# A gated cross-attention and expert block on one core: twelve batches of the schedule in a hardware loop, and some pieces of the schedule moved

## The chip, the cores and the metric

The kernel runs on one core of one Trainium2 chip. Its time is the device time of one execution in microseconds (us), as a median of several runs; the time before is 1717.5 us (three runs, 1715.63 to 1717.73). TensorE is called PE in the profile's rows (its weight loads PEld), VectorE DVE, ScalarE ACT, GpSimd POOL and SyncE, which only issues DMAs here, SP.

## The reference

Sixteen batches of 224 rows of 512 numbers attend to 750 context rows each, with 16 heads of 32 and a sigmoid in place of the softmax; a gated feed-forward of 8 experts follows, each over two batches (448 rows) with 2048 hidden units.

```python
def _L0_xattn_ref(query, key, value, Wq, Wk, Wv, Wo):
    q = (query @ Wq.T).reshape(B, L, H, D) * scale
    k = (key @ Wk.T).reshape(B, -1, H, D)
    v = (value @ Wv.T).reshape(B, -1, H, D)
    scores = jax.nn.sigmoid(jnp.einsum('blhd,bshd->bhls', q, k))
    o = jnp.einsum('bhls,bshd->blhd', scores, v).reshape(B, L, E)
    return o @ Wo.T
...
x = x + jnp.tanh(g_xattn[0]) * _L0_xattn_ref(_layernorm(x, axis=-1), ctx_1024, ctx_1024, ...)
x = x + jnp.tanh(g_ffn[0]) * _L0_ffn_ref(_layernorm(x, axis=-1), L0_ffn_w1, L0_ffn_b1, ...)
```

The expert is `gelu(tokens @ w1 + b1) @ w2 + b2`.

## The kernel before

Each engine has its own instruction stream, written out by hand, and semaphores tie the streams together. Every stream runs `body(b)` for b = -1 to 16 (`batches`), then eight experts (`experts`). In `batches` all bodies are unrolled by Python; in `experts` the experts 2 to 6 are a hardware loop (`Fori`) and 0, 1 and 7 are unrolled.

A body has 12 steps. On TensorE a step is `scores(b, s)` (8 matmuls: 128 rows of keys against the queries, into the four scores banks), at steps 0 and 6 also `heads` (96 small matmuls, probabilities times values), and then the fills that the list of the body names for this step. A fill is one product of 12 matmuls (three terms of a high/low split, four slices of the 512) or a small transpose, into one of three `fill_ps` banks used in turn. K and V fills make keys and values, Q queries, O the output projection, S transposes layer-norm statistics, U transposes the finished rows. ScalarE evacuates each fill, VectorE subtracts to get the low half, GpSimd stores K and Q to DRAM, SP gathers them back into another layout (`gather_k`, `gather_q`) two steps ahead of the scores that read them. Inside a step ScalarE runs in this order: the sigmoid of the step, the fills of the step as they come (`leave`, `leave_v`), and after them `ctx_hi`; VectorE likewise: its part of each fill, then `ctx_lo`, then statistics (`bn_x`, `bn_x1`), `x_norm`, `x_lo`, `moments`.

The names that the change touches:

- `CTX_SPLITS = {5: 0, 6: 1, 7: 2}` says at the end of which step the next batch's context chunks 0, 1, 2 are split into a high part (ScalarE, `ctx_hi`, L781) and a low part (VectorE, `ctx_lo`, L949). A K fill of the first three of a batch (`mt == 0`) waits on TensorE for its chunk. In the usual list `FILL` the first K fills of the next batch are K6 (chunk 0, step 7), K7 (chunk 1, step 8) and K8 (chunk 2, step 9). Step 8 holds K7 and, last, V0; step 9 begins with `scores` and then K8:

```python
c, mt = step_of(i) % 3, step_of(i) // 3
if mt == 0:
    pe.wait_ge(s_ctx_lo, 3 * n + c + 1)
```

- `FILL_FIRST`, `FILL_0`, `FILL_LAST` are the lists of bodies -1, 0 and 15. S1 stands for the layer-norm statistics of batch 1: VectorE computes them (`bn_x(1)`, `moments`, 13 dependent small operations), TensorE transposes them, they go through DRAM and come back broadcast (`load_xT`), `x_norm(1)` applies them in place, ScalarE makes the high half (L863), VectorE the low half (`x_lo`, L1018), and fill Q0 waits for it.
- Body 15: SP has in its queue at step 5 `load_w1(0, 1)`, the first expert weights that go into the space of `k_stage`. It waits for all K stores, and the gathers of steps 8 to 11 stand behind it. The last K fill is K5, at step 7.
- `HIDDEN_AT` names in which steps of body 15 half products of the first expert's hidden layer (6 matmuls each) are done.

Of the kernel before, what the change touches and what calls it, by code (L numbers as in the profile page):

```python
# [36 lines left out]
def flamingo_block(nc, io, scr, out):  # L37

    B, L, D = io["x"].shape
    KT = D // P  # L40
    S = 3 * io["ctxT"].shape[3] // KT
# [7 lines left out]
    E, C, _, _ = io["w1"].shape  # L49
# [19 lines left out]
    FILL_FIRST = [(0, "K", 6), (1, "T", 0), (1, "T", 1), (2, "Q", 0), (3, "Q", 1), (4, "K", 7), (5, "K", 8), (6, "K", 9),  # L69
                  (7, "V", 0), (8, "K", 10), (9, "K", 11), (9, "S", 1)]  # L70
    FILL_0 = [(0, "Q", 6), (0, "Q", 7), (1, "K", 0), (1, "V", 7), (2, "K", 1), (2, "V", 2), (3, "K", 2),
              (3, "V", 3), (4, "K", 3), (4, "V", 4), (5, "V", 5)] + [f for f in FILL if f[0] > 5]
    FILL_LAST = [(0, "K", 0), (0, "K", 1), (1, "K", 2), (1, "O", 0), (1, "V", 2), (2, "K", 3), (2, "V", 3),
                 (3, "K", 4), (3, "V", 4), (4, "V", 5), (5, "O", 1), (7, "K", 5), (8, "S", 0), (9, "U", 0), (10, "U", 1)]
    K_FIRST = {i: n + 1 for n, i in enumerate(i for _, k, i in FILL_FIRST if k == "K")}
    BANK = {(k, i): g % 3 for g, (_, k, i) in enumerate(FILL)}
    BANK_FIRST = {(k, i): g % 3 for g, (_, k, i) in enumerate(FILL_FIRST)}
    BANK_0 = {(k, i): g % 3 for g, (_, k, i) in enumerate(FILL_0)}
    BANK_BESIDE = {(k, i): g % 3 for g, (_, k, i) in enumerate(FILL_LAST)} | {("K", 5): 2, ("S", 0): 2, ("U", 0): 2, ("U", 1): 2}
    BANK_LAST = {("O", 0): 0, ("O", 1): 1, ("U", 0): 2, ("U", 1): 3, ("S", 0): 0}  # L80


# [2 lines left out]
    TURNS = {("T", 0): 24, ("Q", 0): 15}  # L85
    CTX_HI = {1: 2}
    CTX_LO = {1: 1, 2: 2}
    CTX_SPLITS = {5: 0, 6: 1, 7: 2}


    HIDDEN_AT = {8: [(0, 0, 0), (0, 0, 1)], 9: [(0, 1, 0)], 10: [(0, 1, 1)], 11: [(1, 0, 0)], 12: [(1, 0, 1)]}

    def known(b, value):
        return isinstance(b, int) and b == value

    def fills(b):
# [3 lines left out]
        if known(b, 0):  # L100
            return FILL_0
        if known(b, B - 1):
            return FILL_LAST
        if known(b, B):
# [6 lines left out]
    def bank_of(b, kind, i):  # L111
        if known(b, 0):
            return BANK_0[kind, i]
        if known(b, B - 1):
            return BANK_BESIDE[kind, i]
        return (BANK_FIRST if known(b, -1) else BANK)[kind, i]
# [21 lines left out]
    def attends(b):  # L138
        return not isinstance(b, int) or 0 <= b < B

    def follows(b):

        return not isinstance(b, int) or b > 0

    def prepares(b, ahead=1):

        return not isinstance(b, int) or b + ahead < B
# [10 lines left out]
    def alone(eng, sem_, value):  # L158

        at(eng, sem_, value)  # L160
        own(eng)

    def batches(eng, body):

        body(-1, -1, 1)
        body(0, 0, 0)
        body(1, 0, 1)
        for h in range(1, (B - 2) // 2):
            body(2 * h, h, 0)
            body(2 * h + 1, h, 1)  # L170
        body(B - 2, (B - 2) // 2, 0)
        body(B - 1, (B - 2) // 2, 1)
        body(B, B // 2, 0)
# [9 lines left out]
    with ExitStack() as ctx:  # L183
# [133 lines left out]
        def _(sp):  # L317
# [30 lines left out]
            def body(b, h, par):  # L348
                nh, npar = (h, 1) if par == 0 else (h + 1, 0)
                for s in range(STEPS):  # L350
                    if s + 2 < STEPS and attends(b):
                        gather_k(b, s + 2)
                    if s + 2 >= STEPS and prepares(b):
                        gather_k(b + 1, s + 2 - STEPS)
                    if attends(b) and s in (0, 3, 6):
                        gather_q(b, s // 3 + 1)
                    if prepares(b) and s == 10:
                        gather_q(b + 1, 0)
                    if known(b, B - 1) and s == 0:
                        expert_start()  # L360
                    if known(b, B - 1) and s == 5:
                        load_w1(0, 1)
                    if attends(b) and prepares(b) and s in (1, 2, 6):
                        load_ctx(b + 1, nh, npar, {1: 0, 2: 1, 6: 2}[s])
                    if known(b, -1) and s == 4:

                        alone(sp, full["T"], 2)
                        load_x(x_res[:], 1, s_x_in)
                    if s == 4 and attends(b) and prepares(b, 2):

                        alone(sp, full["U"], 2 * b)
                        alone(sp, s_bn[1], 2 * b)
                        alone(sp, s_bn[0], 2 * (b + 2))
                        load_x(x_res[:], b + 2, s_x_in)
                    if s == (11 if known(b, B - 1) else 7) and attends(b):

                        alone(sp, full["U"], 2 * b)
                        alone(sp, s_bn[1], 2 * b)
                        if prepares(b, 2):
                            alone(sp, s_bn[0], 2 * (b + 3))  # L380
                        load_x(x_res[:], b, s_xr_in)
                    if s == 11 and prepares(b, 2):
                        load_xT(b + 2)

            def load_xT(n):
# [389 lines left out]
        def _(act):  # L775
# [69 lines left out]
            def body(b, h, par):  # L845
                nh, npar = (h, 1) if par == 0 else (h + 1, 0)
                for s in range(STEPS):
                    if attends(b):
                        sigmoid(b, s)
                    if s == 0 and follows(b):  # L850
                        o_hi(b - 1, 1)
                    if s == VISIT and attends(b):
                        o_hi(b, 0)
                    for kind, i in fills_at(b, s):
                        if kind == "V":
                            leave_v(b, par, i)
                        else:
                            leave(b, kind, i)
                    if s == 1 and attends(b) and prepares(b):
                        act.wait_ge(s_x_norm, b + 1)  # L860

                        act.wait_ge(full["Q"], KT * (b + 1))
                        nc.scalar.copy(xnT[:, HI], x_t).then_inc(s_x_hi, 1)  # L863
                    if known(b, -1):
                        for n in W_HI.get(s, ()):
                            w_hi(n)
                        if s in CTX_HI:
                            ctx_hi(0, 0, 0, CTX_HI[s])
                        if s == 11:
                            act.wait_ge(s_g_in, 32)  # L870
                            nc.scalar.activation(gate[:], g_in[:], ACT.Tanh).then_inc(s_gate, 1)
                    elif s in CTX_SPLITS and attends(b) and prepares(b):
                        ctx_hi(b + 1, nh, npar, CTX_SPLITS[s])
                    if known(b, B - 1):
                        if s == 3:
                            xt_hi(0)
                        if s == 5:
                            e_hi(0, 1, 0)
                        if s == 8:
                            e_hi(0, 1, 1)  # L880
                        if s == 11:
                            gelu(0, 0)
                    if known(b, B) and s == 2:
                        e_hi(0, 1, 2)
                        e_hi(0, 2, 0)
                    if known(b, B) and s == 10:
                        e_hi(0, 2, 1)
                        gelu(0, 1)
# [57 lines left out]
        def _(dve):  # L946
# [50 lines left out]
            def moments(b, i=0):  # L997

                k = nth("S", b, i)
                at(dve, full["S"], k - 1)  # L1000
                new = [(0, b + 2)] if prepares(b, 2) else []
                new += [(1, b - 1)] if follows(b) else []
                for which, n in new:
                    aggr(which, n)
                rsqrt(k, *new)
# [46 lines left out]
            def body(b, h, par):  # L1052
                nh, npar = (h, 1) if par == 0 else (h + 1, 0)
                for s in range(STEPS):
# [6 lines left out]
                    if known(b, -1):  # L1061
                        for n in W_LO.get(s, ()):
                            w_lo(n)
                        if s in CTX_LO:
                            ctx_lo(0, 0, CTX_LO[s])
                    elif s in CTX_SPLITS and attends(b) and prepares(b):
                        ctx_lo(b + 1, npar, CTX_SPLITS[s])
                    if known(b, -1) and s == 8:
                        bn_x(1)
                        moments(b, 1)  # L1070
                    if s == (6 if known(b, B - 1) else 3) and follows(b):
                        bn_x1(b)
                    if s == 6 and attends(b) and prepares(b, 2):
                        bn_x(b + 2)
                    if s == 0 and attends(b) and prepares(b):
                        x_norm(b + 1)
                    if s == 1 and attends(b) and prepares(b):
                        x_lo(b + 1)
                    if s == (6 if known(b, B - 1) else 7) and (attends(b) or known(b, B)):
                        moments(b)  # L1080
# [153 lines left out]
```

## Time and profile before

| | |
|---|---|
| median of three runs | 1717.5 us (1715.63 to 1717.73) |
| the profiled execution | 1717.5 us, its span 1716.0 us, mean granted TensorE clock 0.993 |
| TensorE matmul busy | 1690.3 us, 99% of the span, 12525 matmuls |
| VectorE, ScalarE, GpSimd busy | 682.3, 777.0, 210.2 us |
| DMA | 315.53 MB, mean 184 GB/s |

The busy share of an engine counts its instructions and not the waits. A row of the timeline gives the start and the length in us, the engine and line, the operation with its output and inputs, how many alike stand behind each other, and in brackets how long the engine was idle before and what ended the idle time. The attention bodies reach from about 31 us to about 1092 us, the experts from there to the end.

### The profile page before, as it was taken

What the parts mean: (1) busy time and instruction counts of PE and PEld (TensorE: products, weight loads), DVE (VectorE), ACT (ScalarE), POOL (GpSimd) and SP (SyncE); (2) the same over time, 40 slices, a digit from 0 to 9 for tenths busy, and PEclk for the clock granted to TensorE, in tenths of its full rate; (3) what the DMA queues carried; (4) which work ended last, traced back from release to release, by engine and by line L of the source; (5) the groups of instructions that cost most, each with busy time, mean ns of one, the idle gap of its engine ahead of it and who ended that gap; (6) DMA issues with size and microseconds to landing.
All of it is one profiled execution on the core that took longest, in us unless ns stands there. A gap on an engine that the chain in (4) does not pass through costs nothing. (4 is left out here: it accounts for less than half of the span.)

```text
span 1716.0 us, 32304 instructions
## 1 busy us (share of the span) xinstructions
PE 1690.3 (99%) x12525; PEld 1510.3 (88%) x12525; DVE 682.3 (40%) x1139; ACT 777.0 (45%) x975; POOL 210.2 (12%) x303
## 2 busy tenths in 40 slices
PE   8999999999999999999999996999999999999999
PEld 7888888888888888898888885899999999999998
DVE  5323322332332232233233223355556464555554
ACT  4545555545555545455455443434333333333332
POOL 1122122122122121122121120000000000000000
PEclk9999999999999999999999998999999999999999
DMA  7887687686687686787786683545263535435351
GB/s 243 232 235 206 186 236 202 180 236 196 190 237 201 193 237 201 199 230 190 202 233 190 197 226 101 159 139 191 104 206 107 183 130 165 154 117 186 101 175 59
DMA packets 199651, 315.53 MB, mean 184 GB/s; under 512 B 25368, under 2 KB 152672, under 8 KB 199520
## 3 DMA queue, kind: packets, MB, share of 16 engines
q1 hardware_dynamic: 176176, 236.05, 49.5%
q0 software_dynamic: 23344, 77.68, 13.0%
q8 instruction: 88, 1.44, 0.4%
q14 instruction: 43, 0.35, 0.1%
HBM read 235.06 MB, written 78.58 MB: 183 GB/s over the span
## 5 line engine op out<-in xcount | busy, mean ns | idle before, releaser
L795 ACT ACTIVATE probs<-scores_ps 125x1792 f32<-125x1792 f32 x192 | 320.4, 1669 | 152.4 <-PE scores_ps L602 122.4
L756 PE MATMUL scores_ps<-ctx_hl,wK 128*128 128x448 f32 x1536 | 316.7, 362 | 0.4 <-ACT st_row L826 0.4
L756 PEld LDWEIGHTS scores_ps<-ctx_hl,wK 128*128 128x128 f32 x1536 | 288.0, 188 | 20.4 <-issue 0.6
L570 PE MATMUL fill_ps<-ctx_hl,wK 128*128 128x250 f32 x2304 | 297.9, 281 | 1.0 <-DVE wK L955 1.0
L570 PEld LDWEIGHTS fill_ps<-ctx_hl,wK 128*128 128x128 f32 x2304 | 280.0, 189 | 7.0 <-issue 5.7
L570 PE MATMUL fill_ps<-wV,ctx_hl 128*125 128x512 f32 x1152 | 281.1, 395 | 0.0
L570 PEld LDWEIGHTS fill_ps<-wV,ctx_hl 128*125 128x125 f32 x1152 | 207.9, 185 | 46.6
L736 PE MATMUL fill_ps<-wQ,wV 128*128 128x448 f32 x1152 | 245.7, 368 | 0.4 <-DVE wV L1109 0.4
L529 POOL DMA_DIRECT2D k_scr<-k_stage x192 | 139.2, 725 | 792.1 <-DVE k_stage L1037 597.5
L736 PEld LDWEIGHTS fill_ps<-wQ,wV 128*128 128x128 f32 x1152 | 217.5, 189 | 18.1 <-DVE wV L1109 0.6
L602 PEld LDWEIGHTS scores_ps<-q_st,k_st 96*125 96x125 f32 x1536 | 191.9, 190 | 30.2 <-DMA k_st<-k_scr 13.9
L602 PE MATMUL scores_ps<-q_st,k_st 96*125 96x224 f32 x1536 | 203.2, 275 | 14.2 <-DMA k_st<-k_scr 13.4
L1037 DVE TENSOR_TENSOR k_stage<-fill_ps,k_stage 128x250 fp32r<-128x250 f32 x192 | 79.9, 416 | 287.5 <-ACT k_stage L819 286.8
L619 PE MATMUL heads_ps<-probs,v_sb 125*32 125x224 f32 x3072 | 151.9, 353 | 0.0
L843 ACT COPY v_sb<-fill_ps 125x512 f32<-125x512 f32 x96 | 56.3, 586 | 195.1 <-PE fill_ps L570 195.1
L619 PEld LDWEIGHTS heads_ps<-probs,v_sb 125*32 125x32 f32 x3072 | 96.6, 110 | 45.5 <-issue 0.3
L924 ACT ACTIVATE q_stage<-fill_ps,b_sb 128x448 f32<-128x448 f32 x96 | 60.8, 635 | 143.1 <-PE fill_ps L736 143.0
L949 DVE TENSOR_TENSOR ctx_hl<-ctx_raw,ctx_hl 128x1000 fp32r<-128x1000 f32 x48 | 57.6, 1200 | 165.7 <-ACT ctx_hl L781 165.7
L1120 DVE CAST ctx_hl<-q_stage 128x896 fp32r<-128x896 f32 x64 | 40.1, 627 | 162.4 <-ACT q_stage L924 162.4
L570 PE MATMUL fill_ps<-xnT,wQ 128*128 128x224 f32 x768 | 96.6, 279 | 0.2 <-DVE wQ L955 0.2
L570 PEld LDWEIGHTS fill_ps<-xnT,wQ 128*128 128x128 f32 x768 | 91.8, 195 | 0.7 <-DVE wQ L955 0.4
L819 ACT CAST k_stage<-fill_ps 128x250 fp32r<-128x250 f32 x192 | 69.8, 363 | 41.3 <-PE fill_ps L570 41.3
(85 smaller groups left out, 1274.0 us busy)
## 6 DMA issues: line engine op xcount, KB each, us to landing
k_st<-k_scr SPq DMA_DIRECT2D x576, 125.0 KB, 3.8
v_sb<-w_in SPq DMA_DIRECT2D x94, 512.0 KB, 4.5
k_scr<-k_stage POOLq DMA_DIRECT2D x192, 250.0 KB, 4.7
ctx_raw<-ctxT_in SPq DMA_DIRECT2D x48, 500.0 KB, 5.7
q_st<-q_scr SPq DMA_DIRECT2D x192, 112.0 KB, 3.4
probs<-w_in SPq DMA_DIRECT2D x32, 512.0 KB, 3.8
x_res<-x_in SPq DMA_DIRECT2D x32, 448.0 KB, 4.3
q_scr<-q_stage POOLq DMA_DIRECT2D x64, 224.0 KB, 5.6
```

Source lines behind the costliest of these rows:

```text
L529: pool.dma_start(scr["k"][j % RING].rearrange("h p s -> p h s"), k_stage[:, j % 3].bitcast(F32)).then_inc(s_k_st[j % RING], 16)
L570: last = pe.matmul(out_, lhsT(kt, a), rhs(kt, c), start=(kt == 0 and t == 0), stop=(kt == KT - 1 and t == 2))
L602: last = pe.matmul(scores_ps[0:ST, j, t * L:(t + 1) * L], k_st3[:, r, j, t * ST:(t + 1) * ST], q_st3[:, slot, j, :], start=True, stop=True)
L619: last = pe.matmul(heads_ps[j * HD:(j + 1) * HD, cols], v_sb[0:ST, v_place(par, 2 * pair + t), mt * P + j * HD:mt * P + (j + 1) * HD], pro ...
L736: last = pe.matmul(hid_ps[bank][:, 0:T], w1[:, slot, a, kt, k * P:(k + 1) * P], xt[:, d, kt, :], start=(kt == 0 and t == 0), stop=(kt == K ...
L756: last = pe.matmul(y_ps[:, dt, 0:T], w2[:, slot, a, k, dt * P:(dt + 1) * P], hid_hl[:, slot, d, k, :], start=(c == 0 and k == 0 and t == 0 ...
L795: nc.scalar.activation(probs[0:ST, s % VISIT], scores_ps[0:ST, :, 0:2 * L], ACT.Sigmoid, scale=SCALE).then_inc(s_probs, 1)
L819: nc.scalar.copy(k_stage[:, j % 3, HI, :], ps[:, 0:SC]).then_inc(hi["K"], 1)
L843: nc.scalar.copy(v_sb[0:ST, v_place(1 - par if i < 2 else par, i % 6), :], fill_bank(b, "V", i)[0:ST, :]).then_inc(done["V"], 1)
L924: nc.scalar.activation(hid[:, k, :], hid_ps[2 * (c % 2) + k][:, 0:T], ACT.Gelu_apprx_tanh, bias=b1[:, 2 * c + k:2 * c + k + 1]).then_inc(s ...
L949: nc.vector.tensor_tensor(ctx_chunk(c, LO), ctx_raw[:, chunk_place(par, c)], ctx_chunk(c, HI).bitcast(F32), ALU.subtract).then_inc(s_ctx_l ...
L1037: nc.vector.tensor_tensor(k_stage[:, j, LO, :], ps[:, 0:SC], k_stage[:, j, HI, :].bitcast(F32), ALU.subtract).then_inc(done["K"], 1)
```

## The change

The change does the following:

1. Bodies 2 to 13 become a hardware loop of three turns with four bodies in each; b is then a register expression, and so are most semaphore values and DRAM addresses.
2. In bodies 0 to 14 context chunk 2 is split at the end of step 8 and no longer of step 7.
3. Batch 1's statistics (S1, `bn_x(1)`, `moments`) move from the end of body -1 to steps 0 and 1 of body 0; with them go `load_xT(1)` (body -1 step 11 to body 0 step 3), `x_norm(1)` (step 0 to 5) and the split of its result (step 1 to 6).
4. In body 15 O1 moves from step 5 to step 2, K5 from step 7 to step 3, `bn_x1` from step 6 to 3, and the first half product of the first expert from step 8 to 7.

```diff
-                  (7, "V", 0), (8, "K", 10), (9, "K", 11), (9, "S", 1)]
-    FILL_0 = [(0, "Q", 6), (0, "Q", 7), (1, "K", 0), (1, "V", 7), (2, "K", 1), (2, "V", 2), (3, "K", 2),
+                  (7, "V", 0), (8, "K", 10), (9, "K", 11)]
+    FILL_0 = [(0, "Q", 6), (0, "Q", 7), (1, "K", 0), (1, "S", 1), (1, "V", 7), (2, "K", 1), (2, "V", 2), (3, "K", 2),
...
-    FILL_LAST = [(0, "K", 0), (0, "K", 1), (1, "K", 2), (1, "O", 0), (1, "V", 2), (2, "K", 3), (2, "V", 3),
-                 (3, "K", 4), (3, "V", 4), (4, "V", 5), (5, "O", 1), (7, "K", 5), (8, "S", 0), (9, "U", 0), (10, "U", 1)]
+    FILL_LAST = [(0, "K", 0), (0, "K", 1), (1, "K", 2), (1, "O", 0), (1, "V", 2), (2, "K", 3), (2, "O", 1), (2, "V", 3),
+                 (3, "K", 4), (3, "V", 4), (3, "K", 5), (4, "V", 5), (8, "S", 0), (9, "U", 0), (10, "U", 1)]
...
-    CTX_SPLITS = {5: 0, 6: 1, 7: 2}
+    CTX_SPLITS = {5: 0, 6: 1, 8: 2}
-    HIDDEN_AT = {8: [(0, 0, 0), (0, 0, 1)], 9: [(0, 1, 0)], 10: [(0, 1, 1)], 11: [(1, 0, 0)], 12: [(1, 0, 1)]}
+    HIDDEN_AT = {7: [(0, 0, 0)], 8: [(0, 0, 1)], 9: [(0, 1, 0)], 10: [(0, 1, 1)], 11: [(1, 0, 0)], 12: [(1, 0, 1)]}
...
-        for h in range(1, (B - 2) // 2):
-            body(2 * h, h, 0)
-            body(2 * h + 1, h, 1)
+        with eng.Fori(0, (B - 4) // 4) as g:
+            for h in (1, 2):
+                body(4 * g + 2 * h, 2 * g + h, 0)
+                body(4 * g + 2 * h + 1, 2 * g + h, 1)
...
-                    if s == 11 and prepares(b, 2):
+                    if known(b, 0) and s == 3:
+                        load_xT(1)
+                    if s == 11 and attends(b) and prepares(b, 2):
                         load_xT(b + 2)
...
-                    if s == 1 and attends(b) and prepares(b):
+                    if s == (6 if known(b, 0) else 1) and attends(b) and prepares(b):
                         act.wait_ge(s_x_norm, b + 1)
...
-                    if known(b, -1) and s == 8:
+                    if known(b, 0) and s == 0:
                         bn_x(1)
-                        moments(b, 1)
-                    if s == (6 if known(b, B - 1) else 3) and follows(b):
+                        moments(0, 1)
+                    if s == 3 and follows(b):
                         bn_x1(b)
                     if s == 6 and attends(b) and prepares(b, 2):
                         bn_x(b + 2)
-                    if s == 0 and attends(b) and prepares(b):
+                    if s == (5 if known(b, 0) else 0) and attends(b) and prepares(b):
                         x_norm(b + 1)
-                    if s == 1 and attends(b) and prepares(b):
+                    if s == (6 if known(b, 0) else 1) and attends(b) and prepares(b):
                         x_lo(b + 1)
```

## Rows read from the trace of the kernel before

**Rows 1.** Waits of TensorE: who for whom, us in total, times, longest
```profile
PE scores_ps L602 <- DMA k_st<-k_scr: 13.4, 1, 13.4
```

**Rows 2.** Timeline of TensorE, steps 7 to 9 of a usual body
```profile
406.74 1.57 PE L570 MATMUL fill_ps<-ctx_hl,wK 128*128 128x250 f32 x12
408.15 2.94 PE L570 MATMUL fill_ps<-wV,ctx_hl 128*125 128x512 f32 x12
410.93 1.03 PE L602 MATMUL scores_ps<-q_st,k_st 96*125 96x224 f32 x8
411.80 2.97 PE L570 MATMUL fill_ps<-ctx_hl,wK 128*128 128x250 f32 x24
```

**Rows 3.** Timeline of ScalarE, evacuation of V0, then of V5 with a context split behind it
```profile
411.13 0.59 ACT L843 COPY v_sb<-fill_ps 125x512 f32<-125x512 f32 x1 [1.96 <-PE fill_ps L570]
...
459.50 0.59 ACT L843 COPY v_sb<-fill_ps 125x512 f32<-125x512 f32 x1 [2.21 <-PE fill_ps L570]
459.98 1.03 ACT L781 CAST ctx_hl<-ctx_raw 128x1000 fp32r<-128x1000 f32 x1
```

**Rows 4.** Timeline of VectorE, the low half of that context chunk
```profile
461.04 1.20 DVE L949 TENSOR_TENSOR ctx_hl<-ctx_raw,ctx_hl 128x1000 fp32r<-128x1000 f32 x1 [9.80 <-ACT ctx_hl L781]
```

**Rows 5.** Timeline of TensorE in body 15, steps 5 to 10 (some rows)
```profile
1047.12 1.11 PE L602 MATMUL scores_ps<-q_st,k_st 96*125 96x224 f32 x8 [0.36 <-ACT probs L795]
...
1050.84 1.03 PE L602 MATMUL scores_ps<-q_st,k_st 96*125 96x224 f32 x8
...
1056.47 1.14 PE L602 MATMUL scores_ps<-q_st,k_st 96*125 96x224 f32 x8
...
1072.38 2.02 PE L602 MATMUL scores_ps<-q_st,k_st 96*125 96x224 f32 x8 [13.37 <-DMA k_st<-k_scr]
...
1078.83 1.03 PE L602 MATMUL scores_ps<-q_st,k_st 96*125 96x224 f32 x8
...
1081.71 1.11 PE L602 MATMUL scores_ps<-q_st,k_st 96*125 96x224 f32 x8 [0.23 <-ACT probs L795]
```

**Rows 6.** Timeline of GpSimd in body 15, the last K store
```profile
1062.93 0.72 POOL L529 DMA_DIRECT2D k_scr<-k_stage  x1 [20.48 <-DVE k_stage L1037]
```

**Rows 7.** Timeline of SP's queue in body 15
```profile
1066.10 0.35 SPq L436 DMA_DIRECT2D k_stage<-w_in  x1
1066.60 1.27 SPq L333 DMA_DIRECT2D k_st<-k_scr  x3
```

**Rows 8.** Timeline of TensorE, end of body -1 and body 0 (some rows)
```profile
34.98 0.34 PE L674 MATMUL fill_ps<-ident,mv 112*8 112x112 f32 x1 [3.35 <-DVE mv L31]
...
43.85 2.96 PE L570 MATMUL fill_ps<-wV,ctx_hl 128*125 128x512 f32 x12
...
76.68 1.50 PE L570 MATMUL fill_ps<-xnT,wQ 128*128 128x224 f32 x12
```

**Rows 9.** Timeline of ScalarE, the table load and first sigmoid, and the high half of x
```profile
35.72 1.28 ACT L795 ACT_TABLE_LOAD   x1
37.13 1.66 ACT L795 ACTIVATE probs<-scores_ps 125x1792 f32<-125x1792 f32 x1
...
47.44 0.94 ACT L863 CAST xnT<-x_raw 128x896 fp32r<-128x896 f32 x1
```

**Rows 10.** Timeline of VectorE in bodies -1 and 0
```profile
31.02 1.28 DVE L961 BATCH_NORM_STATS2 stats<-x_res 112x6 f32<-112x512 f32 x2
...
48.41 1.09 DVE L1018 TENSOR_TENSOR xnT<-x_raw,xnT 128x896 fp32r<-128x896 f32 x1 [0.68 <-ACT xnT L863]
...
75.67 1.28 DVE L961 BATCH_NORM_STATS2 stats<-x_res 112x6 f32<-112x512 f32 x2
```

**Rows 11.** Two stretches of 1 us: TensorE busy, granted clock, DMA share, GB/s
```profile
36.00:37.00 1.00, 1.00 (x7) 0.50 0.09 18
1076.00:1077.00 1.00, 1.00 (x4) 0.50 1.13 225
```

**Rows 12.** Chain that ended last: the same piece in three experts following each other
```profile
1161.53 9.61 PE scores_ps L756 x48
...
1238.90 9.61 PE scores_ps L756 x48
...
1316.28 9.61 PE scores_ps L756 x48
```

**Rows 13.** Page, DMA queues: packets, MB, share of 16 engines
```profile
q8 instruction: 88, 1.44, 0.4%
```

**Rows 14.** One usual body of 65.59 us: busy us and instructions of each engine, granted clock, DMA share, GB/s
```profile
400.88:466.47 65.59, 65.59 (x588) 57.27 (x586) 20.33 (x45) 33.91 (x43) 12.77 (x18) 1.00 0.74 208
```

More of the change, by code:

```diff
@@ L78, in flamingo_block @@
     BANK_0 = {(k, i): g % 3 for g, (_, k, i) in enumerate(FILL_0)}
-    BANK_BESIDE = {(k, i): g % 3 for g, (_, k, i) in enumerate(FILL_LAST)} | {("K", 5): 2, ("S", 0): 2, ("U", 0): 2, ("U", 1): 2}
+    BANK_BESIDE = {(k, i): g % 3 for g, (_, k, i) in enumerate(FILL_LAST)} | {("S", 0): 2, ("U", 0): 2, ("U", 1): 2}
     BANK_LAST = {("O", 0): 0, ("O", 1): 1, ("U", 0): 2, ("U", 1): 3, ("S", 0): 0}
@@ L1000, in moments @@
                 at(dve, full["S"], k - 1)
-                new = [(0, b + 2)] if prepares(b, 2) else []
+                new = [(0, 1 if i == 1 else b + 2)] if attends(b) and (i == 1 or prepares(b, 2)) else []
                 new += [(1, b - 1)] if follows(b) else []
```

## The prediction, made before the changed kernel was run

> **What bounds the kernel now.** I read the page first. TensorE is busy for 99% of the span, so time is gained only where it stands still or runs at the low clock, and lost wherever a new wait reaches it. The list of TensorE's waits comes next: one entry holds most of it, 13.4 us on one gather of keys [rows 1], and the next is 3.35 us for the statistics of batch 1, which stands in brackets in [rows 8]. The windows around both show that TensorE came back from them at a granted clock of 0.50, the 1.2 GHz level, while other stretches have 1.00 [rows 11, 14]. Then I read one usual body, step by step, on three engines. TensorE is busy in all of its 65.59 us [rows 14], but it rests on results that arrive ahead of it, and there are 15 bodies (0 to 14) in which such a lead can be spent. The question for each moved piece is therefore: in which order do ScalarE and VectorE reach it, and when does TensorE ask for it?
>
> **Edit 2, context chunk 2 one step later.** ScalarE works in program order. At the end of step 8 its order is: copy V0, and then `ctx_hi` of chunk 2. V0 is the last fill of step 8, so the copy can't begin before TensorE has finished it, and what TensorE does next is only scores 9, and then K8, which waits for chunk 2. In the usual body V0 ends where scores 9 begins, at 410.93, and K8 begins at 411.80 [rows 2]. ScalarE starts its copy at 411.13; in the one place where a context split stands behind such a copy, it starts 0.48 us after the copy did and takes 1.03 [rows 3], and VectorE starts its 1.20 us 0.03 after that [rows 4]. Put together: 411.13 + 0.48 + 1.03 + 0.03 + 1.20 = 413.87, and with the same 0.03 for the step to TensorE K8 starts at 413.90. That is 2.1 us late, of which some 1.9 would show as idle time, since the last matmul of scores 9 is drawn to 411.96. Nothing covers it: TensorE's own queue is in order, and behind K8 stand K9, S0, Q1 and everything after. Nothing gives it back, for no later wait of the usual body is on the path today. In the kernel before the split stood a step earlier and had about 3 us to spare. Fifteen bodies: 15 x 2.1 = **+31.5 us**. Lower bound 15 x 1.9 = 28.5; nothing at all is excluded by ScalarE's order. The upper bound depends on the clock: after the 3.35 us wait the four groups from 34.98 to 43.85 [rows 8] (scores, Q6 and Q7, scores, K0) took 8.87 us, where two scores at 0.87 and three such fills at 1.41 (a K fill, 406.74 to 408.15) [rows 2] make 5.97 us: 2.9 us lost. If each of the 15 waits brought that, it would be 44 us more. I take no such loss as the likeliest: the two waits that were followed by the low clock were 3.35 and 13.4 us long, and these are 2.
>
> **Edit 4, body 15.** The 13.4 us come about so: K5 is filled at step 7, VectorE takes its low half only behind `bn_x1` and the moments, GpSimd stores it at 1062.93 [rows 6], SP has `load_w1(0, 1)` waiting for that store until 1066.10 and issues the gather for step 8 at 1066.60 [rows 7], and scores 8 start at 1072.38 at half clock [rows 5]. With K5 in step 3 its store goes out about 14 us earlier: by the times below scores 4 start near 1047.2, where K5 ends, the store goes out near 1048.5, and 3.2 us later, as from 1062.93 to 1066.10, SP is free, near 1052. The gather for step 8, with the 5.8 us from issue to use that it has now (1066.60 to 1072.38), is there by 1058. What the steps cost then: up to scores 5 TensorE has O1 (as long as V0, 2.78) and K5 (1.41) more ahead of it [rows 2], so scores 5 come at 1047.12 + 4.19 = 1051.3. Step 5 is now empty, and two scores with little between them are 2.88 us apart, because the sigmoid between them has to free the scores banks (1078.83 to 1081.71 [rows 5]): scores 6 at 1054.2 in place of 1050.84. Step 6 takes 5.63 as before (1050.84 to 1056.47): scores 7 at 1059.8. Steps 7 and 8 hold a half product each, less than the sigmoid takes: scores 8 at 1062.7, later than the gather, and scores 9 at 1065.6. Before, they were at 1078.83. Gain **-13.2 us**, not the whole 13.4 plus the 3 of slow clock, as two steps that were filled now wait for a sigmoid. If the gather were still late by 3 us the gain is 10; if the empty step costs nothing, 15.
>
> **Edit 3, batch 1's statistics.** TensorE ended body -1 at 34.98 - 3.35 = 31.63 [rows 8]. I take the keys and queries for scores 0 as gathered by then, so scores 0, Q6 and Q7 follow at full clock: 31.6 + 0.87 + 2.8 = 35.3. ScalarE loads its table (1.28) and runs the first sigmoid (1.66) [rows 9] from about 32.2 to about 35.3, scores 1 follow, and K0 ends near 37.7. S1 now stands behind K0, and VectorE's chain for it (from the start of `bn_x` at 31.02 to S1 at 34.98, that is 3.96 us [rows 10, 8]) starts only when VectorE has taken Q7's low half, near 36.3. So S1 comes at 40.3: the wait hasn't gone, it is some 2.6 us in another place. V7 starts at 40.3 instead of 43.85, which is 3.5 us won, mostly by the clock. Then the second half: at step 6 of body 0 ScalarE makes the high half of x (0.94 [rows 9]) ahead of context chunk 1, which sets VectorE back by that much; its `bn_x`, which ended at 75.67 + 1.28 = 76.95, ends 0.94 later, and only then does `x_lo` follow (1.09 [rows 10]). That is 78.98 less some overlap, where Q0 started at 76.68 [rows 8]: TensorE waits 2.2 us. Together **-1.3 us**. Between the ends: -3.5 with that second wait hidden, and +2 if the clock falls again at the first.
>
> **Edit 1, the loop.** TensorE, ScalarE and VectorE do the same instructions with register values. The trace has one comparison: the experts. From 1161.53 to 1238.90 an unrolled one took 77.37 us, from 1238.90 to 1316.28 a looped one took 77.38 [rows 12]. So waits on register values and a turn's branch cost TensorE nothing there; I take **0**. There the matmuls come every 0.2 us (48 in 9.61); in `heads` 96 of them take about 4.7 us (the 5.63 of step 6 less its scores), 0.05 us apiece, and whatever the sequencer has to do besides might show. As an upper bound I take 0.5 us in each of 24 `heads`, 12 us. On the code itself: 88 instruction packets took 0.4% of 16 engines' 1716 us [rows 13], 1.25 us each, so a jump back that has to fetch could stop an engine for one or two packets, twice: up to 5 us. A gain has no place to come from, since the usual body has no idle time.
>
> A page bears on this. The Trainium skill, Advanced Engine Details and Errata, section ISA Cache, has lines of 16 KB for 256 instructions and 128 KB in all on TensorE. By that an estimate for this loop: a body has 588 matmuls and 586 weight loads, four bodies some 4,700 instructions or 18 lines, so the loop doesn't fit and each jump back begins with a fetch. The packets in the trace, 1.44 MB in 88, are of that size; the looped expert is far smaller, and can't show it. By the page the loop costs the fetches named above, by the experts' row nothing.
>
> **Sum.** The profiled execution took 1717.5 us with a span of 1716.0, and the median of the runs is 1717.5 too. 1717.5 + 31.5 - 13.2 - 1.3 + 0 = **1734.5 us**.
>
> **The rivals.**
>
> - The clock falls at the new waits too. For: a wait at S1 of 2.6 us is not far from 3.35. Against: nothing between 2 and 3 us in the trace. If a third of the 17 waits brought 2 to 3 us, +11 to 17 us: about 1748. Chance 0.2.
> - The loop costs TensorE: a fetch at each jump (up to 5 us) and the register work in `heads` (up to 12). For: the close spacing there. Against: the equal experts. 1738 to 1750. Chance 0.12.
> - The other side: chunk 2 is in time, so that edits 3 and 4 are what is left, 1717.5 - 14.5 = 1703. It needs ScalarE to split the chunk before V0 is finished. The point at which it decides is a lateness of 14.5 / 15 = 0.97 us per body. For: nothing but the chance that I misread the order of the lists. Against: the order of ScalarE's stream and the two durations of 1.03 and 1.20, whose sum alone is more than the 0.87 of scores 9. Chance 0.04.
> - Body 15 doesn't gain, as another store or gather holds the queue of SP: then 1734.5 + 13.2 = 1748. For: the wait for all K stores is still there, and the gathers stand behind it. Against: some 4 us between the landing at 1058 and scores 8 at 1062.7. Chance 0.07.
>
> **How the numbers follow.** The forecast (1729 to 1740) has 0.57, the rivals 0.2, 0.12, 0.04 and 0.07. Three of the four rivals lie above, so the range reaches up to 1752, and down to 1727, which takes in the 28.5 of the lower bound and 15 for body 15; it leaves out the fourth, and the ends of the clock and loop cases. 0.2% is 3.4 us, about what a measurement of this kernel can tell from no change. Faster: 0.05 (the other side and a little for what I overlooked). Same: 0.05 (half the wait per body, with full gains). Slower: 0.90.
>
> **What would show it.** The waits of TensorE should have a new entry, fills at L570 waiting for VectorE's L949 line (or its new number) 15 times, 1.9 us each, near 29 us in total, and the 13.4 us entry should be gone. A usual body should last 67.7 us instead of 65.59, with K8 starting 3.0 us after scores 9. Body 15 should have gaps before scores 6, 8 and 9 and none on a gather. In body 0 there should be a wait for the statistics at S1 of about 2.6 us and one at Q0 of about 2. If the loop costs something, a body inside it is longer than body 14 by more than that, and if the clock falls, the windows behind some of the 15 waits show 0.50. The prediction is wrong if the usual body stays at 65.6 us, or if its lateness differs from 2.1 us by more than some tenths.

## The result and the profile after

The changed kernel takes 1761.59 us (median of 4 runs, 1759.37 to 1763.98), the kernel before 1717.62 us in the same job: ratio 1.0259, 95% interval 1.0241 to 1.0276. It is slower by 44 us. I had forecast 1734.5 us, with 1752 as the upper end: the sign was right and the size was not.

The profiled execution took 1754.3 us, the fastest of the five; its rows account for 36.8 us. The four others, which have no rows, show a mean granted clock of 0.986 to 0.988 against its 0.991, and are some 7 us longer. The waits of TensorE in it:

```profile
PE fill_ps L573 <- DVE ctx_hl L952: 29.7, 15, 2.1
PE scores_ps L605 <- issue: 4.3, 2, 2.4
PE scores_ps L605 <- ACT probs L798: 3.4, 5, 1.8
PE fill_ps L573 <- DVE xnT L1021: 2.1, 1, 2.1
...
PE fill_ps L677 <- DVE mv L31: 1.6, 1, 1.6
```

The gather of 13.4 us [rows 1] is gone, and the first row is the new wait: 15 times, 29.7 us, as forecast. How it comes about is seen on three engines in steps 8 and 9 of body 1. ScalarE:

```profile
151.77 0.59 ACT L846 COPY v_sb<-fill_ps 125x512 f32<-125x512 f32 x1 [2.26 <-PE fill_ps L573]
152.25 1.03 ACT L784 CAST ctx_hl<-ctx_raw 128x1000 fp32r<-128x1000 f32 x1
```

VectorE:

```profile
153.31 1.20 DVE L952 TENSOR_TENSOR ctx_hl<-ctx_raw,ctx_hl 128x1000 fp32r<-128x1000 f32 x1 [2.84 <-ACT ctx_hl L784]
```

TensorE, first here and then at the same place one body later (the rows of before that answer to these are [rows 2]):

```profile
151.57 1.03 PE L605 MATMUL scores_ps<-q_st,k_st 96*125 96x224 f32 x8
154.66 3.02 PE L573 MATMUL fill_ps<-ctx_hl,wK 128*128 128x250 f32 x24 [2.06 <-DVE ctx_hl L952]
...
219.42 1.03 PE L605 MATMUL scores_ps<-q_st,k_st 96*125 96x224 f32 x8
222.42 4.57 PE L573 MATMUL fill_ps<-ctx_hl,wK 128*128 128x250 f32 x24 [1.97 <-DVE ctx_hl L952]
```

V0's copy, the high half, the low half, K8: the chain is the one forecast, and K8 comes 3.09 us after scores 9 began, where it was 0.87. But the two bodies differ in what follows. The same 24 matmuls (K8, K9) take 3.02 us behind one wait and 4.57 behind the other. The windows say why; first 1 us windows in which TensorE comes back from this wait in body 0, then in body 1 (columns as in [rows 11]):

```profile
84.00:85.00 1.00, 0.00 (x0) 1.00 0.62 158
85.00:86.00 1.00, 0.73 (x5) 0.91 0.93 257
86.00:87.00 1.00, 1.00 (x7) 0.50 0.94 234
...
154.00:155.00 1.00, 0.34 (x3) 1.00 0.82 198
155.00:156.00 1.00, 1.00 (x11) 1.00 1.01 254
```

In body 0 the granted clock fell to 0.50, the 1.2 GHz level, behind 2.06 us of standstill; in body 1, behind 2.06 us too, it stayed at 2.4 GHz. Of the 15 waits in this execution 6 are followed by 4.5 to 4.6 us for K8 and K9 (bodies 0, 2, 5, 7, 11 and 14), and 9 by some 3.05. A body shows it as a whole (one without and one with the fall, from one `heads` to the same `heads` of the next body; [rows 14] has 65.59 us):

```profile
340.28:408.07 67.79, 65.82 (x586) 57.34 (x585) 20.33 (x45) 34.02 (x44) 12.79 (x18) 1.00 0.75 202
547.72:617.08 69.36, 67.40 (x586) 58.89 (x586) 20.31 (x45) 34.03 (x44) 12.78 (x18) 0.98 0.70 197
```

Some 65.6 us became 67.79, that is 2.2 us, and with the fall 69.36, another 1.57. The busy share hides this: TensorE's busy time rose from 1690.3 to 1703.6 us with the same 12525 matmuls, since slower matmuls count as busy.

The second row of the waits is one that I had priced at nothing. TensorE stands still twice, with nothing that the profile shows to wait for, at the two places where the loop jumps back (bodies 5 to 6 and 9 to 10):

```profile
445.71 1.13 PE L605 MATMUL scores_ps<-q_st,k_st 96*125 96x224 f32 x8 [2.36 <-issue]
...
720.63 1.98 PE L605 MATMUL scores_ps<-q_st,k_st 96*125 96x224 f32 x8 [1.95 <-issue]
722.54 5.49 PE L622 MATMUL heads_ps<-probs,v_sb 125*32 125x224 f32 x96
```

The second was followed by the low clock (scores 1.98 for 1.03, `heads` 5.49 for 4.75).

**The account of the profiled execution.** From the starts of the `heads` groups, after against before: the start up to body 0 step 6 -4.8 us; body 0 from there +7.7, of which 2.2 and 1.55 belong to K8 and the rest, +4.0, to the new wait at Q0 and the low clock behind it; the 15 waits for chunk 2 at 2.2 us +33; the low clock behind six of them +9.3; the two jumps 2.6 and 3.8, together +6.4; body 15 -11.4. Sum: -4.8 + 4.0 + 33 + 9.3 + 6.4 - 11.4 = 36.5, against 36.8 measured.

### The profile page after: what moved, and what is told of

Its sections match the earlier page's. It is cut to its first block and busy times, and to the rows that moved or that the text cites. A ratio compares the mean times of both kernels' runs of the same rounds, so it can differ in the third digit from the quotient of the medians.

```text
span 1752.6 us, 34250 instructions
## 1 busy us (share of the span) xinstructions
PE 1703.6 (97%) x12525; PEld 1518.3 (87%) x12525; DVE 681.5 (39%) x1139; ACT 779.0 (44%) x975; POOL 210.4 (12%) x303
## 5 line engine op out<-in xcount | busy, mean ns | idle before, releaser
L573 PE MATMUL fill_ps<-ctx_hl,wK 128*128 128x250 f32 x2304 | 309.2, 287 | 29.7 <-DVE ctx_hl L952 29.7
L573 PEld LDWEIGHTS fill_ps<-ctx_hl,wK 128*128 128x128 f32 x2304 | 290.0, 196 | 38.5 <-DVE ctx_hl L952 25.8
L605 PEld LDWEIGHTS scores_ps<-q_st,k_st 96*125 96x125 f32 x1536 | 191.6, 190 | 25.2 <-issue 15.6
L1123 DVE CAST ctx_hl<-q_stage 128x896 fp32r<-128x896 f32 x64 | 40.1, 627 | 162.3 <-ACT q_stage L927 162.3
```

The source lines that it names most:

```text
L573: last = pe.matmul(out_, lhsT(kt, a), rhs(kt, c), start=(kt == 0 and t == 0), stop=(kt == KT - 1 and t == 2))
L605: last = pe.matmul(scores_ps[0:ST, j, t * L:(t + 1) * L], k_st3[:, r, j, t * ST:(t + 1) * ST], q_st3[:, slot, j, :], start=True, stop=True)
```

## The experiments

Times are medians against the kernel before in the same job (1716.7 to 1718.1 us). Each of the four edits was also run by itself.

**Edit 2 alone.**

```diff
-    CTX_SPLITS = {5: 0, 6: 1, 7: 2}
+    CTX_SPLITS = {5: 0, 6: 1, 8: 2}
```

> Edit 2 alone on the kernel before (chunk 2 split at the end of step 8, everything unrolled). Theory: 15 waits of some 2 us before K8, 2.2 us of delay each, 33 us, and behind a part of them the low clock, 1.5 us each where it comes, so 10 to 22 us more: 1760 to 1773 us. Rival, that the waits alone cost and the rest of the loss comes from the loop: 1751 us. The waits of TensorE on L949 should be 15, near 30 us in total, in either case.

Measured: 1758.37 us against 1717.17, ratio 1.0227 (1.0198 to 1.0256), +41.2 us. The wait row of this kernel:

```profile
PE fill_ps L570 <- DVE ctx_hl L949: 30.9, 15, 2.1
```

In its profiled execution 4 of the 15 were followed by the low clock (4.43 to 4.54 us for K8 and K9). So the loss is above what the lateness alone makes (33), and most of it, low clock included, needs no loop. The time lies between the rival's 1751 and the theory's 1760 to 1773: the low clock is there, but rarer than I had taken it.

**Edit 2 undone, all else kept** (the reverse diff on the changed kernel).

> The changed kernel with edit 2 undone (chunk 2 at step 7, loop and edits 3 and 4 kept). Theory: what edits 3 and 4 give stays (about 14), the two jumps back of the loop cost 2.6 to 4 us each: 1708 to 1712 us, no wait on the context chunks. Rival, the loop as the main unseen cost (some 17 us spread over its bodies): 1720 us or more.

Measured: 1716.66 us against 1717.17, ratio 0.9989 (0.9973 to 1.0006). Edit 2 makes 45 us of the changed kernel's loss. But my 1708 to 1712 was missed, on both terms: measured by themselves below, edits 3 and 4 give 10.9 us and not 14, and the loop costs 9.8 us and not 5 to 8. With these the time comes to 1716.1. This kernel's waits at the jumps:

```profile
PE scores_ps L605 <- issue: 6.2, 2, 3.2
```

**Edit 1 alone.**

```diff
-        for h in range(1, (B - 2) // 2):
-            body(2 * h, h, 0)
-            body(2 * h + 1, h, 1)
+        with eng.Fori(0, (B - 4) // 4) as g:
+            for h in (1, 2):
+                body(4 * g + 2 * h, 2 * g + h, 0)
+                body(4 * g + 2 * h + 1, 2 * g + h, 1)
```

> Edit 1 alone. Theory: two jumps back, 2.4 us of standstill each and at times the low clock behind it, nothing in between: 1722 to 1726 us, bodies inside the loop 65.57 us as before. Rival, register values slow TensorE's stream in heads or elsewhere: 1730 us or more, and looped bodies longer than 65.6 us.

Measured: 1726.93 us against 1717.17, ratio 1.0048 (1.003 to 1.0066), +9.8 us, just above the theory's range. First two bodies inside the loop, then the jumps:

```profile
229.40:294.96 65.56, 65.56 (x587) 57.26 (x586) 20.32 (x45) 33.94 (x43) 12.81 (x19) 1.00 0.74 210
328.16:393.72 65.56, 65.56 (x587) 57.26 (x586) 20.33 (x45) 33.92 (x44) 12.81 (x18) 1.00 0.74 209
```

```profile
428.86 1.16 PE L603 MATMUL scores_ps<-q_st,k_st 96*125 96x224 f32 x8 [3.56 <-issue]
...
696.18 2.02 PE L603 MATMUL scores_ps<-q_st,k_st 96*125 96x224 f32 x8 [3.15 <-issue]
```

A body inside the loop takes 65.56 us, to the hundredth what the same two took unrolled (229.39 to 294.95 and 328.15 to 393.71 us in the kernel before): register values in waits and addresses cost TensorE nothing, `heads` included. All of the cost is at the jumps, 3.1 to 3.6 us of standstill each and the low clock behind: `heads` behind them takes 6.33 and 7.07 us for 4.75.

**Whose code is late: the loop on all engines but TensorE.**

```diff
-            batches(pe, body)
+            batches(pe, body, True)
```

with `batches` unrolled in Python where its third argument is true.

> Edit 1 alone, on all engines but TensorE, whose bodies stay unrolled. Theory (it is TensorE's own code that comes late): 1717 to 1719 us and no idle stretch at the turns. Rival (the jump of SP, ScalarE or another engine holds TensorE up): 1722 us or more, with waits of TensorE on that engine at the turns.

Measured: 1717.05 us against 1716.73, ratio 1.0001 (0.9991 to 1.001): no cost. The `issue` row of TensorE's waits is gone; at one turn a wait of 1.16 us for a sigmoid is left, ahead of which ScalarE was idle for 4.52 us where it had been for 1.51; that this is ScalarE's own jump showing through fits, and no run here shows it apart. The rows of instruction packets in the page's list of DMA queues say whose code they are. Edit 1 alone:

```profile
q8 instruction: 93, 1.52, 0.4%
```

Loop not on TensorE:

```profile
q8 instruction: 88, 1.44, 0.4%
```

So q8 carries TensorE's code. With its two jumps 5 packets of 16 KB more come than with the unrolled code, whose 88 were the number before [rows 13]; without TensorE's loop they are back at 88. What did not happen says as much: eight bodies are no longer written out, 8 x 588 of TensorE's 12525 matmuls, and yet no packet fewer was fetched. So every turn's code came anew, and some 2.5 packets for each jump on top. The Trainium skill (Advanced Engine Details and Errata, ISA Cache) has lines of 16 KB for 256 instructions and 128 KB on TensorE. An estimate from these is that four bodies of some 4,700 instructions overflow it, so that each jump back starts with a fetch; the packets agree. That the standstill is the time of this fetch is argued and not shown by a run of its own. For it speaks that the experts' loop, far shorter, has no `issue` wait at its jumps in the kernel before.

**More jumps: two bodies in a turn.**

```diff
+        with eng.Fori(0, (B - 4) // 2) as g:
+            body(2 * g + 2, g + 1, 0)
+            body(2 * g + 3, g + 1, 1)
```

> Edit 1 alone, but with two bodies in a turn: six turns and five jumps back in place of two. Theory (the loop costs at its jumps, by code that TensorE has to wait for, 5 us each with the low clock behind it, and nowhere else): 1717 + 5 x 4.9 = 1742 us, five idle stretches of about 3 us whose end nothing else released. Rival (the cost lies in the register work, which is the same in both loops): 1727 us.

Measured: 1755.68 us against 1716.73, ratio 1.0223 (1.0206 to 1.0241), +39 us for five jumps, 7.8 us each. That the cost goes with the jumps holds against the rival; my 5 us each was too little. The standstills were 26.5 us in total, and behind all five the scores took 1.98 to 2.02 us for 1.03, the low clock. Of its rows at the jumps two, then its packets:

```profile
299.90 2.02 PE L602 MATMUL scores_ps<-q_st,k_st 96*125 96x224 f32 x8 [5.74 <-issue]
...
717.88 2.01 PE L602 MATMUL scores_ps<-q_st,k_st 96*125 96x224 f32 x8 [6.19 <-issue]
```

```profile
q8 instruction: 101, 1.65, 0.4%
```

13 packets more than unrolled for five jumps, 2.6 each, as many for each jump as in the longer loop (2.5), and yet TensorE stood for 4.7 to 6.2 us each time, against 3.1 to 3.6 there.

**Where in a packet the code lies.** Three forms of that kernel, with 64, 128 and 192 no-operations in TensorE's stream ahead of body -1.

```diff
             turns(44)
+            for _ in range(64):
+                own(pe)
             batches(pe, body)
```

> The loop of two bodies, with 64 no-operations put into TensorE's stream ahead of body -1, which move all its later code by 64 instructions. Theory (a jump back fetches code in packets of 256 instructions, and how long TensorE stands depends on where in a packet the target lies): the five stretches at the turns change from 4.7 to 6.2 us to another length, all five alike. Rival (it depends on how busy the DMA engines are then, and not on the place): 4.7 to 6.2 us as before.

> The same with 128. Theory: a third length, further in the same direction or back to a short one of some 2 to 3 us as in the loop of four bodies. Rival: 4.7 to 6.2 us.

> The same with 192. Theory: a fourth length. Rival: 4.7 to 6.2 us.

Measured, by the five standstills of one profiled execution each: with 64 they were 3.63 to 5.02 us (21.4 in total), with 128 4.93 to 6.15 (27.7), with 192 4.19 to 5.96 (26.1), where the form without had 4.69 to 6.19 (26.5). The five of one kernel are not alike, so the place is not all there is; 64 is lower than the others, so it may be something; with one execution of each kernel (1749.76, 1757.74 and 1756.28 us) neither my theory, five alike and moved together, nor the rival is shown. What sets the length of a jump stays open.

**The low clock, taken away.** The changed kernel with matmuls of no use in the 2 us ahead of K8:

```diff
+                        if (kind, i) == ("K", 8) and attends(b) and prepares(b):
+                            pe.wait_ge(s_o_lo, 2 * b + 1)
+                            work(15)
                         fill(b, kind, i)
```

where `work(n)` is n times `pe.matmul(heads_ps[:, 0:L], w["Q"][:, HI, 0, 0:P], xnT[:, HI, 0, :], start=True, stop=True)`, into a bank that is free then.

> The changed kernel, with 15 more matmuls of 224 columns on TensorE just ahead of K8, of which nothing is used: they fill the 2 us in which it stood still, and move nothing else. Theory (part of the loss is the low clock behind the waits): no low clock behind K8 any more, 10 to 15 falls of 1.5 us saved, about 1742 to 1750 us, with K8 and K9 always taking 3.0 us. Rival (the lateness alone costs): no change, 1759 to 1764 us.

Measured: 1750.16 us against 1718.13, ratio 1.0168 (1.0136 to 1.02), at the upper end of the theory's range and outside the rival's. TensorE in body 1:

```profile
149.84 1.84 PE L711 MATMUL heads_ps<-xnT,wQ 128*128 128x224 f32 x15
152.06 3.03 PE L573 MATMUL fill_ps<-ctx_hl,wK 128*128 128x250 f32 x24 [0.38 <-DVE ctx_hl L959]
```

K8 and K9 take 3.0 us in all 15 bodies; a body still takes 67.78 us, for K8 comes as late as before. So the low clock behind the waits costs the changed kernel 11.4 us by the medians of two jobs (1761.59 to 1750.16) and 15.6 by the two ratios, and the lateness stays. The profiled executions are nearly equal all the same (1754.3 us without these matmuls, 1753.91 with them), for two reasons that lie elsewhere. Around the loop's jumps TensorE stood 7.44 us with them and 4.31 without. And each expert took 78.08 us with them and 77.37 without, with TensorE busy throughout in both, which makes 5.4 us from the first expert to the end. The profiled executions of the next kernel and of edit 2 undone have the 78.08 too, the other fourteen 77.37. None of the edits touches the experts, and where it comes from is open; so where it may be in play, a difference of some 5 us between two kernels is not to be read closely. The six falls counted body by body above (9.3 us) don't depend on it.

**The same with transposes**, `turns(16)` in place of `work(15)`.

> The same with 16 transposes of 128 columns in place of the matmuls, as the kernel does them at its start. Theory: as the run before, if transposes hold the clock as matmuls do (1742 to 1750 us); if they do not, 1759 to 1764 us, with K8 and K9 taking 4.5 us in part of the bodies.

Measured: 1752.76 us against 1718.13, ratio 1.0192 (1.0158 to 1.0226). K8 and K9 take 3.02 to 3.07 us in all bodies: transposes hold the clock here as matmuls do. The 2.6 us between the two lie within the intervals.

**Is it V0's place in ScalarE's order?** The changed kernel, chunk 2 split in step 8 ahead of V0's copy:

```diff
+                        if s == 8 and (kind, i) == ("V", 0) and attends(b) and prepares(b):
+                            ctx_hi(b + 1, nh, npar, 2)
                         if kind == "V":
                             leave_v(b, par, i)
...
-                    elif s in CTX_SPLITS and attends(b) and prepares(b):
+                    elif s in CTX_SPLITS and s != 8 and attends(b) and prepares(b):
```

> The changed kernel, but in step 8 ScalarE splits chunk 2 ahead of V0's evacuation and not behind it. Theory (V0's place in ScalarE's order makes the wait): the 15 waits go, 1714 to 1720 us, as with the split at step 7. Rival (step 8 as such is too late, or ScalarE is too full there): waits of 1 us or more stay and the time is above 1735 us.

Measured: 1716.51 us against 1718.13, ratio 0.9983 (0.9965 to 1.0001). Not one wait on a context chunk is left. The same step, the other side of one copy: 45 us.

**Edit 4 alone.**

```diff
-                 (3, "K", 4), (3, "V", 4), (4, "V", 5), (5, "O", 1), (7, "K", 5), (8, "S", 0), ...
+                 (3, "K", 4), (3, "V", 4), (3, "K", 5), (4, "V", 5), (8, "S", 0), ...
```

with O1 in step 2, `bn_x1` in step 3 and the half product in step 7.

> Edit 4 alone. Theory: the 13.4 us wait goes, two steps that were filled wait for a sigmoid, and the low clock may follow the first of these (1.5 us): 1704 to 1707 us. Rival, that another transfer holds the queue of SP: 1712 us or more, with a wait on k_st still in the list.

Measured: 1706.64 us against 1717.17, ratio 0.9921 (0.9892 to 0.9949), -10.5 us. The gather's wait is gone, and in step 6 there is this:

```profile
1054.87 1.10 PE L602 MATMUL scores_ps<-q_st,k_st 96*125 96x224 f32 x8 [1.84 <-ACT probs L795]
1055.90 6.43 PE L619 MATMUL heads_ps<-probs,v_sb 125*32 125x224 f32 x96
```

Step 5 is empty, scores 6 wait 1.84 us for the sigmoid, and `heads` runs at the low clock (6.43 us for 4.75).

**Edit 4 with O1 left where it was** (step 5, `bn_x1` behind it).

> Edit 4 with O1 left at step 5 (only K5 to step 3, the half product to step 7, bn_x1 to step 5). Theory (O1 out of step 5 left TensorE waiting 1.8 us for a sigmoid): that wait goes, 1703 to 1705 us. If the gather of step 8 then comes late instead, 1706 us or more.

Measured: 1702.37 us against 1716.73, ratio 0.9913 (0.9897 to 0.993), -14.4 us. `heads` takes 4.75 us again. The time is just below my 1703 to 1705 and TensorE waits for no gather in body 15. Medians of two jobs are compared here, but 4 us is more than their runs spread.

**Edit 3 alone** (S1 behind K0 in body 0, `x_norm(1)` in step 5, its split in step 6).

> Edit 3 alone. Theory: the wait for the statistics moves and shrinks to 2 us, a wait of 2 us at Q0 and at times the low clock behind it are new: between -2 and +1 us, 1715 to 1718 us. Rival (the move gives what it saves at S1): 1712 us.

Measured: 1717.7 us against 1718.13, ratio 0.9995 (0.9977 to 1.0012): nothing. The wait of 3.35 us [rows 8] became two:

```profile
PE fill_ps L676 <- DVE mv L31: 2.2, 1, 2.2
PE fill_ps L572 <- DVE xnT L1020: 2.1, 1, 2.1
```

**Both ends put right**: `k5_early`, S1 behind V7, `x_norm(1)` at step 4 and its split at step 5; unrolled, chunk 2 at step 7.

```diff
-                  (1, "K", 0), (1, "S", 1), (1, "V", 7),
+                  (1, "K", 0), (1, "V", 7), (1, "S", 1),
...
-                    if s == (5 if known(b, 0) else 0) and attends(b) and prepares(b):
+                    if s == (4 if known(b, 0) else 0) and attends(b) and prepares(b):
                         x_norm(b + 1)
...
```

> k5_early, and edit 3 put right: S1 behind V7, x_norm(1) at step 4 and its split at step 5 of body 0. Theory (both waits of edit 3 are waits on order): neither wait is left and the 6 us of the first wait and its low clock are won: 1697 to 1700 us. If the DRAM round trip of the statistics is too long for this, a wait at Q0 or on x_mr appears and the time is 1701 us or more.

Measured: 1695.38 us against 1716.73, ratio 0.9874 (0.9858 to 0.9891). It beats both kernels, the one before by 21 us, and lies just below my 1697 to 1700. Its waits of TensorE, the first four:

```profile
PE heads_ps L707 <- POOL ident L513: 1.7, 1, 1.7
PE scores_ps L604 <- ACT probs L797: 1.6, 4, 0.6
PE fill_ps L635 <- DVE x_res L987: 1.2, 1, 1.2
PE scores_ps L604 <- DMA k_st<-k_scr: 0.7, 1, 0.7
```

S1 had waited for VectorE because it was asked for just before it was ready; one fill later it costs nothing. The mean granted clock is 1.0.

## Why the prediction was wrong

It stopped at 1734.5 us, and the time is 1761.6, outside the range. Step by step:

- **Edit 2, the lateness.** Forecast +31.5 us, 2.1 per body, 15 times, on K8. Measured 2.2 per body, 33 us, with the same chain on the same engines. Mechanism right, size right; the step from VectorE to TensorE is 0.15 us (154.51 to 154.66) and not the 0.03 that I took over from the other pair of engines.
- **Edit 2, the clock.** This is the step that failed most. I took no low clock behind the new waits, "the two waits that were followed by the low clock were 3.35 and 13.4 us long, and these are 2". The trace of before had no wait between 2 and 3 us, so it said nothing on these, and I let silence count as no. Waits of 2.06 us brought it in 6 of 15 cases in the profiled execution, at 1.55 us each; filling them with work took 11 to 16 us off. As a rival it had a chance of 0.2 and a time of 1748, from edits otherwise as forecast; there a third of the waits brought 2 to 3 us each, here more of them brought 1.5 each, so that its total of 11 to 17 us was near for reasons that were in part luck.
- **Edit 1.** Taken as 0, on the experts, which are looped and showed none. Measured +9.8 us alone. The register values cost nothing, as I said; the jumps cost 5 us each. I had the price of a fetch, "up to 5 us" for two jumps at one or two packets of 1.25 us each, and had worked out from the figures of the Trainium skill (Advanced Engine Details and Errata, ISA Cache) why the experts could not show it, and still took the experts' row. TensorE stood 3.1 to 3.6 us at each jump, with 2.5 packets for each beyond the unrolled code, and the low clock followed. This rival had 0.12.
- The two rivals were not exclusive of each other. Both came true, and together they give 1734.5 + 11.4 + 9.8 = 1756, beyond a range that allowed for one at a time. They share a part of their cause, the clock behind a short standstill, so they belonged together. The 2.7 us that edit 4 fell short of, 1.5 of lateness and 0.9 of edit 3 bring it to 1760.8, against 1761.6.
- **Edit 4.** Forecast -13.2 us, measured -10.5 alone. The times of scores 6, 8 and 9 behaved as worked out (waits of 1.84, 0.62 and 0.51 us), and most of what is missing, 1.7 of 2.7 us, is once more the low clock, in `heads`.
- **Edit 3.** Forecast -1.3 us, measured -0.4, within the interval of nothing. Both waits are where I put them (S1, Q0); the one at S1 was 1.6 to 2.2 us for 2.6, and in the changed kernel the low clock followed the one at Q0.
- The parts add up: measured alone, the four edits make +41.2 + 9.8 - 10.5 - 0.4 = +40.1 us, and together 44, which the intervals allow. What decides whether a wait of 2 us is followed by the low clock was not settled: waits of equal length went both ways in one execution. Also open is the length of a jump's standstill.

## What to carry to other kernels

Where an engine works in program order, the question for a moved piece is not which step it stands in but what stands ahead of it there: one copy between it and its user was worth 45 us over 15 bodies. Allow, in the price of a new wait of some 2 us on TensorE, for the low clock behind it, and don't take a loop to be free because a small one is: look at the instruction packets of that engine, which should become fewer if the turn's code stays at hand, and here became more. An engine that is the bound can stay unrolled while the others loop.

## What I had not expected of the hardware

- Standstills of TensorE of 1.96 to 2.06 us were followed by the 1.2 GHz level in 6 of 15 cases, and in 4 of 15 (all of 2.06 us) in the kernel with edit 2 alone; 1.84 us was followed by it too (`heads` 6.43 us for 4.75).
- A jump back in a loop of 2,300 to 4,700 TensorE instructions fetched the turn's code anew and 2.5 packets of 16 KB on top, and stopped the engine for 1.95 to 3.89 us in the long loop (six kernels) and 3.6 to 6.2 us in the short one (four kernels). The jumps of the other four engines cost this kernel nothing that can be measured (ratio 1.0001).
- Sixteen transposes in the gap held the clock as well as 15 matmuls did: K8 and K9 took at most 3.07 us in all 15 bodies.
- The experts, the same code in every kernel here, took 77.37 us each in the profiled executions of fourteen kernels and 78.08 in those of three, at a granted clock of 1.00 and with no standstill in either. What tells them apart is open.
